# A decoder layer on one core: two of eight products with C on VectorE, other banks for the first group, the last two rows interleaved

## The edit

VectorE's steps with a product with C become those with s % 8 in 1 and 5: 16 of 64 steps of a group in place of 24. GpSimd makes the product in the other 48. The projections of the first group are written to banks of the attention and bank 3, not all to bank 3, and leave out most waits for a bank. The two rows of the last group get a set of buffers and semaphores each (a Lane): the second row's lie in banks 0 to 3 and in memory of the scan, which is over by then, and the instructions of the two rows alternate. All four engines' lists are put in another order; iterations -1, 32 and 33 have lists of their own.

```diff
-    DVE_C = [s for s in range(64) if s % 8 in (1, 4, 7)]
+    DVE_C = [s for s in range(64) if s % 8 in (1, 5)]
...
+        def prep_bank(j, use, q=0):
+            if not first(j):
+                return PS_B
+            return {"h": PS_ATT + q, "ts": PS_ATT, "bc": PS_ATT + 1, "dt": (PS_ATT + 2, PS_ATT + 3, PS_ATT, PS_B)[q]}[use]
...
+        lanes = (
+            Lane(PS_ATT, qk[:], o_sb[:], nmax[:], probs, ...),
+            Lane(0, hc0[:]..., part(spare, 4096, NJ, H), ...))
+        def lane(g, b):
+            return lanes[1 if isinstance(g, int) and g == NG and b == 1 else 0]
...
             def h_in(j, q, cur):
-                if q < 2:
+                if first(j):
+                    pass
+                elif q < 2:
...
-                        last = nc.tensor.matmul(ps[:, PS_B, a * NT:(a + 1) * NT], w_in[:, slot, k, a * P:(a + 1) * P],
+                        last = nc.tensor.matmul(ps[:, prep_bank(j, "h", q), a * NT:(a + 1) * NT], w_in[:, slot, k, a * P:(a + 1) * P],
...
+            def first_iteration(g):          # TensorE
+                j = g + 1
+                transposed_x(g, 0, False, False)
+                transposed_x(g, 1, False, False)
+                h_in(j, 0, False)
+                h_in(j, 1, False)
+                gate_in(j, 0, False)
+                h_in(j, 2, False)
+                gate_in(j, 1, False)
+                h_in(j, 3, False)
+                gate_in(j, 2, False)
+                ts_in(j, False)
...
+            def last_iteration(g, p1, p2):   # TensorE
...
+                    attention(g, p2, 0, "s", 2)
+                    attention(g, p2, 1, "s", 0)
+                    attention(g, p2, 0, "s", 3)
+                    attention(g, p2, 0, "shift")
+                    attention(g, p2, 1, "s", 1)
+                    attention(g, p2, 0, "st", 0)
+                    attention(g, p2, 1, "s", 2)
+                    attention(g, p2, 0, "st", 1)
...
             def iteration(g, cur, nxt, p1, p2):   # VectorE
+                if p2:
+                    shift("e", g - 2, 0)
                 if cur:
                     scan(g, 0)
                     scan(g, 1)
+                if p2:
+                    shift("e", g - 2, 1)
+                if cur:
                     times_c(g, 1)
-                if p2:
-                    shift("e", g - 2, 0)
...
```

More of the change, by code:

```diff
@@ L2 @@
 from concourse import mybir
+from collections import namedtuple
 from contextlib import ExitStack
@@ L538, in attention_x @@
             def attention_x(g, b):
-                if b:
-                    act.wait_ge(v_ps, g * GB + 1)
-                normalise("t", g, b, xb[:], x_res, xb_done)
+                L = lane(g + 1, b)
+                if b and L is lanes[0]:
+                    act.wait_ge(L.v_ps, g * GB + 1)
+                normalise("t", g, b, L.xb, x_res, L.xb_done)
             def step_size(j, q):
@@ L719, in iteration @@
                 if cur:
-                    decays(g, 9)
+                    decays(g, 10)
+                if p1:
+                    squares("t", g - 1, 0)
                 if nxt:
                     variance("a", g + 1, 0)
-                    variance("a", g + 1, 1)
+                if p1:
+                    variance("t", g - 1, 0)
+                if cur:
+                    decays(g, 11)
+                    decays(g, 12)
+                if p1:
+                    squares("t", g - 1, 1)
+                    attention_x(g - 1, 0)
+                if cur:
+                    decays(g, 13)
+                    decays(g, 14)
                 if p2:
                     router_exp(g - 2)
-                if cur:
-                    decays(g, 10)
+                if nxt:
+                    variance("a", g + 1, 1)
                 if p1:
-                    variance("t", g - 1, 0)
+                    attention(g, p2, 0, "qk", 0)
+                    attention(g, p2, 0, "qk", 1)
                 if p2:
@@ L759, in iteration @@
                 if cur:
-                    decays(g, 17)
+                    decays(g, 16)
                 if p1:
                     attention(g, p2, 0, "v")
+                if cur:
+                    decays(g, 17)
+                if nxt:
+                    x_norm(j, 0)
+                if cur:
+                    decays(g, 18)
+                    soft_exp(g, 1)
+                if nxt:
+                    x_norm(j, 1)
+                if cur:
+                    decays(g, 19)
+                    decays(g, 20)
                 if nxt:
                     x_copy(j, 0)
-                if cur:
-                    skip_term(g, 2)
-                    decays(g, 18)
                 if p1:
@@ L951, in iteration @@
                     decays(g, 63)
+                if nxt:
+                    soft_one(j, 0)
+                    soft_ln(j, 0)
                 if p1:
@@ L959, in iteration, with first_iteration @@
                     variance("e", g - 1, 1)
-            iteration(-1, False, True, False, False)
+            def first_iteration(g):
+                j = g + 1
+                total(j, 0)
+                total(j, 1)
+                squares("a", g + 1, 0)
+                squares("a", g + 1, 1)
+                variance("a", g + 1, 0)
+                variance("a", g + 1, 1)
+                x_norm(j, 0)
+                x_norm(j, 1)
+                x_copy(j, 0)
+                x_copy(j, 1)
+                tap3(j, 0)
+                tap3(j, 1)
+                gate_raw(j, 0)
+                tap3(j, 2)
+                gate_raw(j, 1)
+                tap3(j, 3)
+                u_silu(j, 0)
+                u_silu(j, 1)
+                u_silu(j, 2)
+                u_silu(j, 3)
+                ts_copy(j)
+                gate_silu(j, 0)
+                step_size(j, 0)
+                step_size(j, 1)
+                bc_rows(j)
+                soft_exp(j, 0)
+                soft_one(j, 0)
+                soft_ln(j, 0)
+                skip_term(j, 0)
+                step_size(j, 2)
+                soft_back(j, 0)
+                skip_term(j, 1)
+                gate_raw(j, 2)
@@ new lines, in last_iteration @@
+            def last_iteration(g, p1, p2):
+                if p2:
+                    experts_norm(g - 2, 0)
+                    experts_norm(g - 2, 1)
+                if p1:
+                    y_back(g - 1, 7)
+                    squares("t", g - 1, 0)
+                if p2:
+                    experts_x(g - 2, 0)
+                if p1:
+                    variance("t", g - 1, 0)
+                if p2:
+                    experts_x(g - 2, 1)
+                if p1:
+                    attention_x(g - 1, 0)
+                    squares("t", g - 1, 1)
+                    variance("t", g - 1, 1)
+                if p2:
+                    router_exp(g - 2)
+                if p1:
+                    attention(g, p2, 0, "qk", 0)
+                    attention(g, p2, 0, "qk", 1)
+                    attention_x(g - 1, 1)
+                if p2:
+                    experts_silu(g - 2)
+                if p1:
+                    attention(g, p2, 0, "qk", 2)
+                    attention(g, p2, 0, "qk", 3)
+                    attention(g, p2, 0, "v")
+                    attention(g, p2, 1, "qk", 0)
+                    attention(g, p2, 1, "qk", 1)
+                    attention(g, p2, 1, "qk", 2)
+                    attention(g, p2, 1, "qk", 3)
+                    attention(g, p2, 1, "v")
+                    attention(g, p2, 0, "exp", 0)
+                    attention(g, p2, 0, "exp", 1)
+                    attention(g, p2, 0, "exp", 2)
+                    attention(g, p2, 0, "exp", 3)
+                    attention(g, p2, 0, "o", 0)
+                    attention(g, p2, 0, "exp", 4)
+                    attention(g, p2, 0, "exp", 5)
+                    attention(g, p2, 0, "exp", 6)
+                    attention(g, p2, 1, "exp", 0)
+                    attention(g, p2, 1, "exp", 1)
+                    attention(g, p2, 0, "exp", 7)
+                    attention(g, p2, 1, "exp", 2)
+                    attention(g, p2, 1, "exp", 3)
+                    attention(g, p2, 0, "o", 1)
+                    attention(g, p2, 1, "o", 0)
+                    attention(g, p2, 0, "wide")
+                    attention(g, p2, 1, "exp", 4)
+                    attention(g, p2, 1, "exp", 5)
+                    attention(g, p2, 1, "exp", 6)
+                    attention(g, p2, 1, "exp", 7)
+                    attention(g, p2, 1, "o", 1)
+                    attention(g, p2, 1, "wide")
+                    squares("e", g - 1, 0)
+                    variance("e", g - 1, 0)
+                    squares("e", g - 1, 1)
+                    variance("e", g - 1, 1)
@@ L1210, in gate_in @@
                 slot, k = ((1, 1), (1, 2), (1, 3), (0, 3))[q]
-                if q < 2:
+                if first(j) and q < 3:
+                    pe.wait_ge(xt_done["a"], 2)
```

(137 more changed lines are left out.)

700 lines of the change are left out of this document (359 added, 341 removed).

## The computation

```python
x = x + mamba(layernorm(x))                    # state-space mixer
x = x + banded_attention(layernorm(x), ctx)    # 8 heads, keys within 64 positions
x = x + experts(layernorm(x))                  # 8 experts, the two best weigh in

# the mixer, I = 1024 channels, N = 16 states
h_in, gate = split(x @ in_proj_w.T)
u  = silu(causal_conv(h_in, 4 taps) + conv_b)
ts, Bm, Cm = split(u @ x_proj_w.T)
dt = softplus(ts @ dt_proj_w.T + dt_proj_b)
h[t] = exp(dt[t] * A) * h[t-1] + dt[t] * u[t] * Bm[t]    # for every channel and state
y  = (sum over n of h[.., n] * Cm[.., n] + D * u) * silu(gate)
out = y @ out_proj_w.T
```

## Baseline

| what | value |
|---|---|
| time, median of 3 | 4977.84 us (4977.36 to 4978.13) |
| profiled execution, its own time | 4972.81 us |
| its span | 4971.0 us |
| mean granted TensorE clock | 0.982 |
| TensorE busy | 4574.1 us (92%) |
| VectorE busy | 4434.0 us (89%) |
| ScalarE busy | 4400.9 us (89%) |
| GpSimd busy | 4196.7 us (84%) |

### Profiler output for the unedited kernel

The page is one execution under the profiler, slowest core; times in us unless marked ns, Lnnn a source line. Parts: engine busy times, 40 slices in busy tenths (PEclk is TensorE's granted clock), DMA queues, the critical chain, the costliest instruction groups (busy, mean ns, idle before and its releaser), DMA issues.

```text
span 4971.0 us, 143017 instructions
## 1 busy us (share of the span) xinstructions
PE 4574.1 (92%) x52548; PEld 3357.0 (68%) x52548; DVE 4434.0 (89%) x6051; ACT 4400.9 (89%) x9310; POOL 4196.7 (84%) x3467
## 2 busy tenths in 40 slices
PE   4799999999999999999999999999999999999976
PEld 3666666766766776776776767676666677666653
DVE  2899999999999999999999999999999999999961
ACT  3798999999999999999999999999999999999862
POOL 2988898888898888898888898888889888888860
PEclk8899999999999999999999999999999999999996
DMA  3212222212222221222221222221222221122100
GB/s 124 79 46 71 76 78 78 82 54 67 76 78 78 82 69 52 82 76 78 78 82 38 85 77 75 81 82 40 80 76 78 78 82 56 64 77 77 65 14 7
DMA packets 119316, 350.46 MB, mean 71 GB/s; under 512 B 18688, under 2 KB 19456, under 8 KB 118528
## 3 DMA queue, kind: packets, MB, share of 16 engines
q1 hardware_dynamic: 118656, 341.51, 20.7%
HBM read 323.64 MB, written 17.83 MB: 69 GB/s over the span
## 4 chain that ended last, share of the span: by engine, by line
PE 47%; DVE 18%; POOL 12%; issue 11%; ACT 8%; DMA 2%; DVEq 1%; SPq 0%; ACTq 0%; POOLq 0%
PE ps L1204 9%; PE ps L1156 9%; POOL ring L320 8%; PE ps L1224 5%; DVE ring L1542 5%; POOL ring L329 4%; DVE ps L1542 4%; PE ps L1100 4%; PE ps L1111 3%; DVE nmax L1564 3%; ACT ps L498 3%; PE ps L1072 3%; PE ps L1233 2%; DMA x_new<-in_x 2%; PE ps L1034 1%
## 5 line engine op out<-in xcount | busy, mean ns | idle before, releaser
L320 POOL TENSOR_TENSOR ring<-du,bc 128x512 f32<-128x512 f32 x2048 | 2579.3, 1277 | 486.6 <-PE ps L1156 368.0
L498 ACT ACTIVATE ps<-delta,a_neg 128x254 f32<-128x254 f32 x4096 | 1771.6, 468 | 39.5 <-DVE ring L1542 31.3
L329 POOL TENSOR_TENSOR ring<-ring,bc 128x512 f32<-128x512 f32 x1280 | 1621.6, 1277 | 110.7 <-DVE ring L1542 109.5
L1542 DVE TENSOR_TENSOR_SCAN ring<-ps,ring 128x512 f32<-128x512 f32 x1280 | 1542.5, 1213 | 143.9 <-ACT ps L498 123.9
L1156 PE MATMUL ps<-ident,ring 128*128 128x128 f32 x8192 | 1073.3, 276 | 70.2 <-POOL ring L329 65.5
L1156 PEld LDWEIGHTS ps<-ident,ring 128*128 128x128 f32 x8192 | 925.0, 142 | 179.1 <-issue 99.6
L1542 DVE TENSOR_TENSOR_SCAN ps<-ps,ring 128x512 f32<-128x512 f32 x768 | 933.5, 1215 | 48.8 <-ACT ps L498 39.2
L1526 DVE TENSOR_TENSOR ring<-ps,bc 128x512 f32<-128x512 f32 x768 | 526.4, 685 | 19.0
L657 ACT ACTIVATE probs_mem<-ps 128x768 f32<-128x768 f32 (+1 forms) x512 | 449.8, 912 | 66.8 <-PE ps L1100 63.4
L1224 PE MATMUL ps<-w_in,xt_a 128*128 128x256 f32 x2048 | 484.2, 391 | 20.9 <-ACT delta L550 12.0
L1204 PE MATMUL ps<-xt_a,w_in 128*128 128x256 f32 x2048 | 475.9, 386 | 8.5 <-DVE hc L1646 4.1
(11 more groups left out here) (140 smaller groups left out, 6381.0 us busy)
## 6 DMA issues: line engine op xcount, KB each, us to landing
w_in<-in_w_in SPq DMA_DIRECT2D x256, 512.0 KB, 3.6
bc<-bc_rows SPq DMA_DIRECT2D x256, 512.0 KB, 5.5
x_new<-in_x SPq DMA_DIRECT2D x32, 512.0 KB, 6.7
x_res<-in_x SPq DMA_DIRECT2D x32, 512.0 KB, 6.2
enc<-in_ctx SPq DMA_DIRECT2D x64, 256.0 KB, 3.2
out<-x_att SPq DMA_DIRECT2D x32, 512.0 KB, 3.2
w_outp<-in_w_outp SPq DMA_DIRECT2D x1, 2048.0 KB, 7.9
bc_rows<-bc_sb SPq DMA_DIRECT2D x128, 8.0 KB, 1.5
```

What stands on the lines that cost most here:

```text
L320: nc.gpsimd.tensor_tensor(ring[:, s % RING, :].rearrange("p (n t) -> p n t", n=2), du[:, q % 2, (ic % 2) * NT:(ic % 2 + 1) * NT].rearrange ...
L329: nc.gpsimd.tensor_tensor(ring[:, s % RING, :], ring[:, s % RING, :], bc[:, s % RS, 2:4, :].rearrange("p a t -> p (a t)"), ALU.mult).then_ ...
L498: nc.scalar.activation(ps[:, bank("step", s), (n % 2) * NT:(n % 2 + 1) * NT].rearrange("p (b t) -> p b t", b=GB)[:, :, 1:T], delta[:, ic, ...
L1542: nc.vector.tensor_tensor_scan(state, ps[:, bank("step", s), :], ring[:, s % RING, :], 0.0, ALU.mult, ALU.add).then_inc(h_done, 1)
```

## Timing with the edit

Run time went down by 1.7%.

| | before | after |
|---|---|---|
| time, median (runs) | 4977.6 us (4977.08 to 4978.13, 4) | 4891.8 us (4886.05 to 4896.02, 4) |
| span of the profiled execution | 4971.0 us | 4884.2 us |
| mean granted TensorE clock | 0.982 | 0.989 |

The ratio is 0.9827, with a 95% interval of 0.981 to 0.9844: 1.7% faster. 86 us went, in a span of 4971.0 us 86.8.

The account below looks back on a forecast made before the run. The prediction took TensorE to bound the loop, busy 141.0 of 148 us, with the other engines close. From 4978 us it took 19 for the loop, 12 for the head and 32 for the tail: 4915 us, range 4880 to 4955.

Parts of the forecast that it names:

- the tail: Last two rows, 113 us in series: side by side one fills the other's waits, about 80 us, 32 us less.
- The head: First projection to x projection: with a bank for each, TensorE need not wait for ScalarE or the convolution; about 12 us go.
- the loop: Scan loop: VectorE's slack and fewer held PSUM banks recover part of TensorE's 7 idle us; 0.6 us a group, 19 us.
- GpSimd as the loop's bound: Loop: GpSimd, with 6 us of slack, sets the period; 2.5 us more a group, 5012 us; chance of slower 0.08.

## Looking back

### Why the prediction was right, and where its terms were off

**The main cause.** Of 86 us gained, 48 are the tail: with the last two rows put back in series through one set of buffers, and nothing else undone, the changed kernel took 4943.9 us beside 4981.3 of before, and 4891.8 us with them alternating. The head brought 23 to 24 us, and the loop, with the iterations at its ends, 13 to 14. By the runs the parts are 48.4, 23.2 and 14.2 us, by cutting the two traces 49.0, 24.3 and 13.4. Either set adds up by the way it is made; what counts is that the two agree part by part. The loop's part is the least certain, 7 to 17 us by the runs' interval.

**The total.** The forecast was 4915 us, between 4880 and 4955, from 19 us for the loop, 12 for the head and 32 for the tail. The time, 4891.8, lies inside; the direction came out, and the tail as the largest part. But 86 us were gained where 63 were forecast, and every one of the three terms was mis-sized, two too small and one too large; that the errors partly cancel is luck.

**The tail: 32 us forecast, 48 measured.** The forecast was that one row's work fills the other's waits, so that two chains of 113 us in series would take about 80. From the first projection of the attention to the norm of the experts they took 113.3 us before and 69.8 after, 43.5 us less; another 5 us went ahead of that stretch, which the forecast didn't count. What was left out is TensorE's clock. In series, the clock granted in the attention of the last two rows was 0.50 to 0.87, and TensorE waited in nearly every step for VectorE's maximum or ScalarE's exponential; alternating, it was 0.91 to 1.00, and 16 transposed score products took 1.01 us in place of 1.85. A kernel with the rows in series and 36 products that nobody reads put into TensorE's waits shows the clock's part alone: 35.7 us of work were added, the clock was 1.00 in that attention, and the tail took 142.9 us in place of 155.8. So at least 13 us are clock and at most 36 are waits filled. From above, TensorE's own work in this attention took 66.2 us in series and 45.2 alternating, so the clock's part is at most 21 us and the waits' at least 27: near the 32 that were forecast for them. The trace of before had it: in stretches of 20 us its tail was at 0.57 to 0.85, while the loop had 1.00. The Trainium skill ("TensorE: Matmul & The Clock Gate", Part 1, "What's actually happening") has the clock at 1.2 GHz for an array that has been idle and at 2.4 GHz for one at work, and says that "activity releases the throttle". By that, the trace agrees: the same chain ran at the higher level as long as work was added to it, and fell to 0.69 and 0.59 behind that.

**The head: 12 us forecast, 24 measured.** The step was that a bank for each projection frees TensorE from ScalarE and the convolution. From the first projection to the x projection the chain took 47.1 us before and 29.3 after, 18 us, and between the groups of projections TensorE now waits for neither. The banks, the waits left out and the new list came together, and no run separates them. The seven groups of 16 projections follow each other with gaps of 0.2 to 0.3 us for the next weights. Timeline of TensorE, after (start, duration, what, idle before):

```profile
42.13 3.62 PE L1371 MATMUL ps<-xt_a,w_in 128*128 128x256 f32 x16
45.97 3.69 PE L1394 MATMUL ps<-w_in,xt_a 128*128 128x256 f32 x16 [0.22 <-DMA w_in<-in_w_in]
49.51 3.72 PE L1371 MATMUL ps<-xt_a,w_in 128*128 128x256 f32 x16
...
57.96 3.72 PE L1403 MATMUL ps<-u,w_xt 128*128 128x256 f32 x16 [0.89 <-ACT u L676]
```

Here too a part is the clock. Before, three of the six groups ahead of the x projection, and that projection itself, took 5.42 us each; after, those from the third on take 3.6 to 3.7 us, at a granted clock of 1.00 (the first two took 9.65 us together). One of the slow groups of before and its window (the clock is the third number from the end):

```profile
38.36 5.42 PE ps L1204 x16
```

```profile
38.36:43.78 5.42, 5.41 (x16) 4.14 (x16) 0.00 (x0) 0.00 (x0) 0.00 (x0) 0.69 0.00 0
```

At 1.7 us each, the three groups make an estimated 5 of the 18 us, so some 13 are the waits, as forecast. The rest of what I missed, 6 us, lies behind the x projection (21.4 us before to the first product on GpSimd, 15.4 after): 1.7 us of it is that projection, the others are mostly the step sizes, which no longer wait for bank 3. My sum stopped at the x projection. The head's gain is worth nearly its whole length: with the head put back as well, the kernel lost another 23 us.

**The loop: 19 us forecast, 13 to 14 measured.** The forecast was 0.6 us a group, 31 groups. In the two traces the period of iterations 2 to 30 fell by twice that, from 148.1 to 146.9 us, 34 us; three other traces with the same loop have 147.0 to 147.5, so the fall is 0.6 to 1.2 us, 18 to 34 us. What was missed are the iterations at the ends, where TensorE has little to do. The first scan iteration has no attention and no experts, was 134.1 us and became 145.3 (142.9 to 147.0 in the traces with this loop); the last went from 142.8 to 150.7 (145.4 to 151.1). The eight moved products of 1.29 us are 10.3 us a group, and in the first iteration they lie almost bare on the path: with the new division alone, in the old order, it took 145.3 us too. 21 us were given back in three iterations (12 to 21 in the four traces). That 19 and 14 lie close together is luck: a larger gain and a loss that was not counted nearly cancel. The figures were in the forecast itself, 141.5 us of GpSimd a group, but it was compared with TensorE's 141 in the loop only.

**The rival: GpSimd as the loop's bound, 5012 us.** It did not come about with this order. GpSimd's 6 us of idle time a group sufficed, and taking 8.4 us from it gained only 1.1 us a group. Another order shows how close it is: the new division with the lists of before took 5311 us, 158.6 us an iteration. TensorE's waits for GpSimd's products rose by about 4.5 us an iteration, which lost 10.5; what the rest comes from is open. The forecast's reason for the loop's gain, that a lighter VectorE and fewer held banks fill part of TensorE's idle time, has not been shown. What the loop's gain owes to the division and what to the order stays open: neither was run with the other refitted, and where each was combined with the other's old half by a simple rule, both kernels lost over 300 us.

### What to carry to other kernels

Cost the fill and the drain of a pipeline as stretches of their own. Work moved to an engine with slack in the loop can lie bare in an iteration where the others have less to do, and a serial chain of two independent rows at the end can be worth more than anything in the loop. Where TensorE waits in every step, read the granted clock of that stretch: filling its waits with other rows' work shortens its own instructions too. In lists of work ordered by hand, don't expect a change in who does what to pay before the order is fitted to it: here both mixtures of old and new, made by a simple rule, were over 6% slower.

### What the runs showed of the hardware that was not expected

- Added matmuls made a program shorter: 36 products of 128x512 fp32 (35.7 us of TensorE) in the waits of a serial chain raised the granted clock from between 0.50 and 0.87 to 1.00 and took 12.9 us off it, 15.7 us off the program's median.
- At the lower clock 32 products with v took 3.26 us, at the higher 1.65, and the 16 score products 1.85 and 1.01: over 1.8 times, so such chains of small matmuls feel the clock nearly in full.
- GpSimd's product of two fp32 operands took 1278 to 1290 ns for 512 elements a partition and 1109 ns for 432, so 2.1 to 2.3 ns an element and some 130 to 200 ns beside. The Trainium skill ("GPSIMD Engine Reference", "Elementwise — side-by-side cycle accounting") has about 2.6 cycles an element for it, by its 1.2 GHz an estimated 2.2 ns. The trace agrees.
